# Attention in pairs of query tiles: the last quarter of a pair's products in the next step, raw loads issued by GpSimd, the addition behind the low parts

**Profiler page.** The page is one execution under the profiler, slowest core; times in us unless marked ns, Lnnn a source line. Parts: engine busy times, 40 slices in busy tenths (PEclk is TensorE's granted clock), DMA queues, the critical chain, the costliest instruction groups (busy, mean ns, idle before and its releaser), DMA issues. The chain is left out here.

```text
span 1156.9 us, 19637 instructions
## 1 busy us (share of the span) xinstructions
PE 955.5 (83%) x5700; PEld 730.3 (63%) x5700; DVE 956.9 (83%) x1705; ACT 718.6 (62%) x969; POOL 363.9 (31%) x404
## 2 busy tenths in 40 slices
PE   3847888988989898898989889898987668999990
PEld 2635676766767666676766666676765646777760
DVE  6468798988989887898989889988997469888885
ACT  1445677876867877687678677767886232444440
POOL 3150114311611331151224115121511313177760
PEclk8977899989989998998999899999999667999996
DMA  9968999998999899999989999998999496033327
GB/s 157 149 180 143 184 177 171 195 182 160 195 185 192 163 176 185 174 178 193 184 160 188 189 176 174 197 185 160 195 175 194 112 276 244 28 98 101 103 82 234
DMA packets 574779, 196.58 MB, mean 170 GB/s; under 512 B 543184, under 2 KB 566416, under 8 KB 574480
## 3 DMA queue, kind: packets, MB, share of 16 engines
q1 hardware_dynamic: 565776, 171.94, 74.1%
q0 software_dynamic: 8960, 24.13, 10.1%
HBM read 51.32 MB, written 14.68 MB: 57 GB/s over the span
## 5 line engine op out<-in xcount | busy, mean ns | idle before, releaser
L668 DVE CUSTOM_DVE_ANT_0 pr<-slot,mask 128x1024 f32<-128x1024 f32 x256 | 307.5, 1212 | 80.1 <-PE slot L499 63.0
L521 PE MATMUL po<-turned,v 128*128 128x256 f16 x1024 | 292.4, 286 | 86.4 <-DMA turned<-parts 76.5
L680 DVE SCALAR_TENSOR_TENSOR parts<-pr,parts 128x1024 f16<-128x1024 f32 x256 | 346.4, 1394 | 7.9 <-ACT parts L584 7.7
L573 ACT ACTIVATE pr<-pr,nbias 128x2048 f32<-128x2048 f32 x128 | 256.3, 2003 | 73.4 <-DVE nbias L673 64.7
L522 PE MATMUL po<-turned,v 128*128 128x256 f16 x1024 | 290.0, 283 | 0.0
L523 PE MATMUL po<-turned,v 128*128 128x256 f16 x1024 | 289.3, 282 | 0.0
L584 ACT ACTIVATE parts<-pr 128x1024 f16<-128x1024 f32 x256 | 257.4, 1048 | 40.1 <-DMA turned<-parts 34.8
L405 POOL TENSOR_TENSOR xacc<-xacc,y 128x512 f32<-128x512 f32 x64 | 99.5, 1554 | 471.8 <-ACT y L596 471.8
L498 PE MATMUL slot<-kh,q 128*128 128x512 f32 x512 | 226.3, 442 | 15.1 <-DMA kl<-kl 10.3
L521 PEld LDWEIGHTS po<-turned,v 128*128 128x128 bf16 x1024 | 103.8, 101 | 176.1 <-issue 151.5
L499 PE MATMUL slot<-kl,q 128*128 128x512 f32 x512 | 209.6, 409 | 0.0
(11 more groups left out here) (169 smaller groups left out, 1275.2 us busy)
## 6 DMA issues: line engine op xcount, KB each, us to landing
w<-in_L_ffn_expert_w_dram SPq DMA_DIRECT2D x16, 384.0 KB, 10.6
mask<-in_adj_dram POOLq DMA_DIRECT2D x4, 1024.0 KB, 29.0
v_all<-turned SPq DMA_DIRECT2D x4, 1024.0 KB, 10.4
turned<-parts SPq DMA_TRANSPOSE x256, 4.5
raw_v<-v_all SPq DMA_DIRECT2D x7, 512.0 KB, 3.9
kh<-kh POOLq DMA_DIRECT2D x14, 256.0 KB, 3.0
kl<-kl POOLq DMA_DIRECT2D x14, 256.0 KB, 2.9
w<-in_L_ffn_expert_w_dram SPq DMA_DIRECT2D x16, 192.0 KB, 10.9
```

Of the source, the lines that this page charges most:

```text
L521: pe.matmul(o, two, high, start=(kt == 0), stop=False)
L573: act.activation(pr[:, i, :], pr[:, i, :], ACT.Exp, bias=nbias[:, i:i + 1], scale=EXP_SCALE, accum_out=rsum[:, m % 2, j:j + 1]).then_inc(s ...
L668: dve.tensor_tensor_reduce(pr[:, i, cols], slots[k % NS][:, :], mask[:, qt, cols], 1.0, -3.0e38, ALU.add, ALU.max, mx[:, i, half:half + 1] ...
L680: dve.scalar_tensor_tensor(parts[:, u % 4, 1, :], pr[:, (2 * m + j) % 4, cols], LIFT, parts[:, u % 4, 0, :], ALU.mult, ALU.subtract).then_ ...
```

**Starting point.**

| quantity | value |
|---|---|
| time, median of 3 runs (lowest to highest) | 1155.63 us (1154.76 to 1156.75) |
| profiled execution, its own time | 1158.65 us |
| profiled execution, span | 1156.9 us |
| busy in the whole span: TensorE, VectorE, ScalarE, GpSimd | 955.5, 956.9, 718.6, 363.9 us |
| busy from 160 to 880 us (720 us): TensorE, VectorE, ScalarE, GpSimd | 629.52, 637.77, 544.41, 209.85 us |
| same stretch: granted clock, DMA share, bytes | 0.95, 0.96, 181 GB/s |
| low parts (L680), 256 of them: mean, shortest, median | 1394, 1210, 1218 ns |
| addition on GpSimd (L405), 64 of them: mean, shortest | 1554, 1258 ns |

**Task.**

```python
# _layernorm(x), then attention over 8 heads with an adjacency mask, then experts
keys = jnp.einsum('nj,hjk->hnk', node_matrix, Wks)       # node_matrix 2048 x 256, keys 64 wide
queries = jnp.einsum('nj,hjk->hnk', node_matrix, Wqs)
values = jnp.einsum('nj,hjk->hnk', node_matrix, Wvs)
atts = jnp.einsum('hqk,hmk->hqm', queries, keys) / key_dim ** 0.5
atts = atts - 1e+16 * (1.0 - adj)[None, :, :]
atts = jax.nn.softmax(atts, axis=-1)
return jnp.einsum('hqm,hmk,hko->qo', atts, values, Wo)
...
x = x + _L0_gnn_ref(_layernorm(x, axis=-1), adj, L0_gnn_Wks, L0_gnn_Wqs, L0_gnn_Wvs, L0_gnn_Wo)
x = x + _L0_ffn_ref(_layernorm(x, axis=-1)[None], ...)[0]   # 16 experts, top 2, and a shared one
```

**Patch.** The sixteen products of a pair were all issued in one step. Now twelve are issued in that step, beginning after the second half of scores instead of the first, and the last four (`tail`) in the step after, behind its first half of scores, or ahead of it in the first step of a head. The plans of ScalarE and VectorE put E one place later, and ScalarE puts W later. The raw loads of the next head's weights and values are issued by GpSimd instead of SyncE, on semaphores that the first, still SyncE's, loads no longer share. The refill of the values is spread over two steps, and GpSimd's addition follows refill and key copies and waits until both low parts of the step's first tile (number 4n+2) are written.

```diff
--- before.py
+++ after.py
@@ -103,6 +103,7 @@
         s_lnh = sem("s_lnh")
         s_lnl = sem("s_lnl")
         s_rawqk = sem("s_rawqk")
+        s_rawqk_first = sem("s_rawqk_first")
         s_rawwv = sem("s_rawwv")
         s_wv = sem("s_wv")
         s_vall = sem("s_vall")
@@ -112,6 +113,7 @@
         s_v = sem("s_v")
         s_v_used = sem("s_v_used")
         s_rawo = sem("s_rawo")
+        s_rawo_first = sem("s_rawo_first")
         s_wqk = sem("s_wqk")
         s_wo = sem("s_wo")
         s_wqk_used = sem("s_wqk_used")
@@ -148,7 +150,8 @@
 
 
             s = [("S", j, half) for j in range(2) for half in range(2)] if n < LAST else []
-            pv = [("PV", kt) for kt in range(NT)] if 2 <= n < LAST + 2 else []
+            pv = [("PV", n - 2, kt) for kt in range(NT - QT)] if 2 <= n < LAST + 2 else []
+            tail = [("PV", n - 3, kt) for kt in range(NT - QT, NT)] if n >= 3 else []
             w = [("W",)] if n >= 3 else []
             if n == 0:
                 out_, t = [("K", 0), ("K", 1)], 0
@@ -160,12 +163,12 @@
             if n == 1:
                 return s
             if n >= LAST:
-                return pv[:8] + w + pv[8:]
+                return tail + pv + w
             if last_pair(n):
-                return s[:1] + pv[:4] + s[1:2] + pv[4:8] + w + s[2:3] + pv[8:12] + [("K", 0)] + s[3:] + pv[12:] + [("K", 1)]
+                return s[:1] + tail + s[1:2] + pv[:4] + s[2:3] + pv[4:8] + w + [("K", 0)] + s[3:] + pv[8:] + [("K", 1)]
             if n % PAIRS == 0:
-                return s[:1] + pv[:8] + w + s[1:2] + pv[8:12] + s[2:3] + pv[12:] + s[3:]
-            return s[:1] + pv[:4] + s[1:2] + pv[4:8] + w + s[2:3] + pv[8:12] + s[3:] + pv[12:]
+                return tail + s[:1] + pv[:8] + s[1:2] + w + s[2:3] + pv[8:] + s[3:]
+            return s[:1] + tail + s[1:2] + pv[:4] + s[2:3] + pv[4:8] + w + s[3:] + pv[8:]
 
         def scalar_plan(n):
 
@@ -180,8 +183,8 @@
                 return x_[0] + h_[0] + x_[1] + h_[1]
             e, w = ([("E",)], [("W",)]) if n >= 3 else ([], [])
             if last_pair(n):
-                return x_[0] + e + h_[0] + w + ks[:1] + x_[1] + ks[1:] + h_[1]
-            return x_[0] + e + h_[0] + w + x_[1] + h_[1]
+                return x_[0] + h_[0][:1] + e + h_[0][1:] + w + ks[:1] + x_[1] + ks[1:] + h_[1]
+            return x_[0] + h_[0][:1] + e + h_[0][1:] + x_[1] + w + h_[1]
 
         def vector_plan(n):
 
@@ -197,7 +200,7 @@
                 return s[:2] + low[0] + r + [("M", 2)] + s[2:] + [("M", 2)] + low[1]
             if n == 2:
                 return s[:2] + low[0] + r + [("M", 3)] + s[2:] + [("M", 3)] + low[1]
-            return s[:1] + e + s[1:2] + low[0] + r + s[2:3] + ks[:1] + s[3:] + ks[1:] + low[1]
+            return s[:2] + e + low[0] + r + s[2:3] + ks[:1] + s[3:] + ks[1:] + low[1]
 
         SLOT, HI = {}, {}
         for n in range(LAST + 3):
@@ -238,15 +241,15 @@
         early = pr[:, :, :].rearrange("p a n -> p (a n)").rearrange("p (t d) -> p t d", d=D)
         wv_raw = pr[:, 3, N - J * H * DK:N]
 
-        def load_qk(eng, h):
+        def load_qk(eng, h, loaded):
             for s_, w in enumerate((Wqs, Wks)):
                 src = w[bass.ds(h, 1), :, :].rearrange("a (j p) k -> p (a j) k", p=P)
-                eng.dma_start(raw_qk[:, :, s_, :], src).then_inc(s_rawqk, 16)
-
-        def load_wo(eng, h):
+                eng.dma_start(raw_qk[:, :, s_, :], src).then_inc(loaded, 16)
+
+        def load_wo(eng, h, loaded):
             for half in range(2):
                 eng.dma_start(raw_o[half * DK:(half + 1) * DK, :],
-                              Wo[bass.ds(h, 1), :, :].rearrange("a k d -> (a k) d")).then_inc(s_rawo, 16)
+                              Wo[bass.ds(h, 1), :, :].rearrange("a k d -> (a k) d")).then_inc(loaded, 16)
 
         def load_v(eng, h):
             eng.dma_start(raw_v[:, :, :], v_all[bass.ds(h, 1), :, :].rearrange("a p (t k) -> (a p) t k", k=DK)).then_inc(s_rawv, 16)
@@ -261,11 +264,11 @@
             for g in range(NT // TC):
                 sp.dma_start(xacc[:, g * TC:(g + 1) * TC, :],
                              x[g * TC * P:(g + 1) * TC * P, :].rearrange("(t p) d -> p t d", p=P)).then_inc(s_x[g], 16)
-            load_qk(sp, 0)
+            load_qk(sp, 0, s_rawqk_first)
             for h in range(H):
                 sp.dma_start(wv_raw.rearrange("p (j h k) -> p j h k", j=J, h=H)[:, :, h, :],
                              Wvs[h].rearrange("(j p) k -> p j k", p=P)).then_inc(s_rawwv, 16)
-            load_wo(sp, 0)
+            load_wo(sp, 0, s_rawo_first)
             for a in range(2):
                 sp.wait_ge(s_hi, 2 * a + 1)
                 copy_k(sp, kh, a, s_copied_first[a])
@@ -295,19 +298,8 @@
                     for half in range(2):
                         if 0 <= m < LAST:
                             turn(m, j, half, off)
-                if 3 <= n < LAST:
-                    if c == 3 and h < H - 1:
-                        sp.wait_ge(s_wqk, 2 * (h + 1) + off["head2"])
-                        sp.sem_inc(s_sync_tick)
-                        load_qk(sp, h + 1 + off["head"])
-                        sp.wait_ge(s_v, 16 * (h + 1) + off["v"])
-                        sp.sem_inc(s_sync_tick)
-                        load_v(sp, h + 1 + off["head"])
-                        sp.wait_ge(s_wo, 2 * (h + 1) + off["head2"])
-                        sp.sem_inc(s_sync_tick)
-                        load_wo(sp, h + 1 + off["head"])
-
-            attention(sp, step, ("half_tile", "pair", "head", "head2", "v"))
+
+            attention(sp, step, ("half_tile", "pair"))
 
         @block.gpsimd
         def _(pool):
@@ -337,10 +329,10 @@
                 pool.tensor_tensor(low, raw, f32(high), ALU.subtract).then_inc(done, 1)
 
             def split_qk(h, off):
-                split(wh[:, :, :, :], wl[:, :, :, :], raw_qk[:, :, :, :], s_rawqk, (h + 1) * 32 + off["wo"], s_wqk, 2 * h + off["head2"])
+                split(wh[:, :, :, :], wl[:, :, :, :], raw_qk[:, :, :, :], *((s_rawqk_first, 32) if h == 0 else (s_rawqk, h * 32 + off["wo"])), s_wqk, 2 * h + off["head2"])
 
             def split_wo(h, off):
-                split(woh[:, :], wol[:, :], raw_o[:, :], s_rawo, (h + 1) * 32 + off["wo"], s_wo, 2 * h + off["head2"])
+                split(woh[:, :], wol[:, :], raw_o[:, :], *((s_rawo_first, 32) if h == 0 else (s_rawo, h * 32 + off["wo"])), s_wo, 2 * h + off["head2"])
 
             def split_v(part, raw, before):
 
@@ -377,33 +369,27 @@
                     pool.wait_ge(s_v, 4 * part)
                 split_v(part, v_stage[:, 0, ts, :], 4 * part)
 
+            pool.wait_ge(s_vstored, 16 * (NT // TC))
+
             def step(n, off):
                 c, h = n % PAIRS, n // PAIRS
-                def refill(parts_):
-                    if c == 1 and PAIRS <= n < LAST:
-                        for part in parts_:
-                            if part in (0, 2):
-                                pool.wait_ge(s_v_used, 2 * (h - 1) + part // 2 + 1 + off["head2"])
-                            else:
-                                pool.wait_ge((s_pv_half, s_pv)[part // 2], PAIRS * h + off["pair"])
-                            if part == 0:
-                                pool.sem_inc(s_pool_tick)
-                                pool.wait_ge(s_rawv, h * 16 + off["raw"])
-                            else:
-                                pool.sem_inc(s_pool_tick)
-                                pool.wait_ge(s_v, 16 * h + 4 * part + off["v"])
-                            pool.sem_inc(s_pool_tick)
-                            split_v(part, raw_v[:, part * QT:(part + 1) * QT, :], 16 * h + 4 * part + off["v"])
-
-                refill((0, 1))
-                if n >= 3:
-                    m = n - 3
-                    pool.wait_ge(s_y, 2 * m + 2 + off["tile"])
-                    if m > 0:
-                        pool.wait_ge(s_add, m + off["pair"])
-                    xt = xacc[:, m % PAIRS * 2:m % PAIRS * 2 + 2, :]
-                    pool.tensor_tensor(xt, xt, y[:, :, :], ALU.add).then_inc(s_add, 1)
-                refill((2, 3))
+
+                def refill(part):
+                    if part in (0, 2):
+                        pool.wait_ge(s_v_used, 2 * (h - 1) + part // 2 + 1 + off["head2"])
+                    else:
+                        pool.wait_ge((s_pv_half, s_pv)[part // 2], PAIRS * h + off["pair"])
+                    pool.sem_inc(s_pool_tick)
+                    if part == 0:
+                        pool.wait_ge(s_rawv, h * 16 + off["raw"])
+                    else:
+                        pool.wait_ge(s_v, 16 * h + 4 * part + off["v"])
+                    pool.sem_inc(s_pool_tick)
+                    split_v(part, raw_v[:, part * QT:(part + 1) * QT, :], 16 * h + 4 * part + off["v"])
+
+                if c in (1, 2) and PAIRS <= n < LAST:
+                    for part in (2 * c - 2, 2 * c - 1):
+                        refill(part)
```

(24 more changed lines are left out.)

**Predicted.** The prediction took VectorE to set the pace, with waits caused by TensorE's order. About 25 us of waits plus 20 us of low parts, less 8 us, made 37 us gained: 1119 us, between 1090 and 1152.

**After the run.** New time over old: 0.9552, so faster.

The changed kernel takes 1104.50 us (median of four runs, 1102.31 to 1107.80) against 1156.19 us before (four runs, 1154.76 to 1159.12): the ratio is 0.9552, with a 95% interval of 0.9519 to 0.9585, or 51.7 us less. The profiled execution has a span of 1104.3 us.

What follows compares the result with a forecast made beforehand.

Steps and rivals of the forecast that it cites:

- The sum: Whole kernel: 45 us from shorter waits and low parts, less 8 us, gives 37 us gained.
- Step 1: VectorE's waits for TensorE, roughly 8 us a head: 3 to 4 come back over seven heads, about 25 us.
- Step 2: Long waits come once a head, behind raw loads (4.43 us); at its start the tail fills the copied-keys wait.
- Step 3: SyncE's queue: the raw loads leave it, easing the once-a-head wait behind them (4.43 us at 549.58), within the 25 us.
- Step 4: GpSimd's addition starts behind VectorE's low parts instead of meeting them; perhaps 20 us of the low parts' 45 us goes.
- Step 5: DMA keeps a pair from going under about 10.2 us and some gain becomes waits for transposes: 8 us off.
- The other side: Second-half transposes wait for the moved tail: 1 us a pair over 61 pairs, ending at 1180 us; slower 0.12.

**Why the prediction was right, and where its steps missed.**

The forecast was 1119 us, between 1090 and 1152, and the measured time is 1104.5 us: faster, as forecast, and inside the range, with a gain of 51.7 us against 37.

**The main cause** is the new order: a pair's products start later, their last quarter runs in the next step, and the split of the result (E), the scaled projection y and the refill of the values move with them. Alone, with the addition free and the loads on SyncE, it took the kernel from 1155.35 to 1120.00 us, 35 of the 52 us. And without it the other parts gained nothing: with the old plans of TensorE, ScalarE and VectorE and everything else changed the kernel took 1166.80 us against 1156.10 for the kernel before. Before the change TensorE stood 76.5 us for turned weights, and VectorE 63.0 us for TensorE's scores behind them; with the new order alone these are 38.4 and 30.3 us, with the whole change 26.4 and 21.7 us. The order also takes GpSimd's addition off part of VectorE's low parts, 19.3 us of VectorE's work. That work alone is not the cause: with only y scaled later in the old order the low parts lost 33.6 us and the kernel 7.4. How much of the 35 us belongs to the later products, and how much to E and the refill, was not run. TensorE's granted clock went up with it, from 0.95 to 0.98 between 160 and 830 us; no run tells what that gave.

**The sum.** The forecast added 25 us of waits and 20 us of low parts and took 8 off for new waits. In the profiles these are 41.3 us (VectorE's waits for scores, 63.0 to 21.7), 33.8 us and 20.9 us. All three were too small, the two gains by 30 us together and the deduction by 13; that the errors partly cancel, so that the time came inside the range, is luck. The direction and the two mechanisms, slack for TensorE's reads and the addition off the low parts, were right.

**Step 1, the waits: VectorE would get back 25 us of its waits for TensorE, by some 2 us more slack at each read and the raw loads out of SyncE's queue.** The cause was half right, the size too small: 41.3 us came back, and none of it by the loads. The slack at a read was not measured by itself.

**Step 2, the waits were placed once a head, at its start and behind the raw loads.** That was half right, and at a head's start for another reason than the one given, that the tail fills the wait for the copied keys. TensorE stood only 8.2 us in 7 times for them before, from 160 to 830 us, and still 5.7 us in 7 times after. VectorE's wait for scores there, 2.99 us a head as a mean of six heads, stood behind the projection, for which TensorE waits for the split result: 2.64 us at 590.26 us, and VectorE behind it 2.86 us at 593.07 us. It is gone, but in the next pair VectorE now waits 2.15 us for scores where it waited 0.29, so the two pairs together took 31.34 us before (20.46 and 10.88) and 30.86 after. The pair behind the loads gained 2.10 us (14.72 to 12.62). Two thirds of the 7.5 us a head came from the other five pairs, 56.99 us together before and 52.05 after, mostly by the shorter low parts: one of them, in which VectorE waits for no other engine in either kernel, went from 11.16 to 10.07 us, and the 1.09 us are what a pair of low parts took longer beside the addition.

**Step 3, the raw loads would no longer hold up SyncE's queue.** That was wrong as a cause. With the loads put back on SyncE alone the kernel took 1105.13 us against 1104.50, and the pair behind them 12.48 us against 12.62. Around the loads of one head the transposes landed after 7.1 us in the median with GpSimd issuing the loads, and after 4.7 with SyncE issuing them, where they waited behind the loads instead. It is the order that shortened this pair, from 14.72 us.

**Step 4, the addition off the low parts: 20 us.** The low parts lost 33.8 us (1394 to 1259 ns each); the term was too small, and it was put down to the wait alone. The new order by itself took 19.3 us of it (327.1 us of low parts with the order alone, against 346.4), since the projection is scaled later and the addition then falls beside the mask additions in most pairs. The wait for the low parts brought the rest and holds the addition there in every pair: without it the changed kernel took 1121.99 us, 17.5 us more. What is left of the collisions (a mean of 1259 against a median of 1217 ns) is the refill: in six heads of the timeline every lengthened low part ran beside one of its operations, and none beside the addition.

The Trainium skill (SBUF — State Buffer, section Who interferes with whom) says that a VectorE instruction with two SBUF inputs contends with a GpSimd instruction that reads SBUF, and that one with at most one SBUF input, outside the two-port modes, does not. The traces agree: the low parts, with two, grow from 2.35 to 3.44 us a pair of them beside the addition, and the mask additions, with one, took 1.20 and 1.22 us beside it.

**Step 5, 8 us taken off, since the DMA would not let a pair go under 10.2 us and some of the gain would turn into waits for transposes.** The floor did not bind. Plain pairs take 10.05 to 10.10 us, with VectorE busy 9.85 of 10 us and the DMA moving 212 GB/s, so 10.2 us, worked out from a stretch of 215 GB/s, was too strict. The waits did come, and larger: VectorE's idle time ahead of the low parts, behind transposes, went from 7.9 to 28.8 us. From 160 to 830 us it is 14.2 us, all of it behind the raw loads, once a head.

**The other side, transposes that wait for the moved tail.** It did not happen: in the changed kernel SyncE's queue waited for TensorE's products 1.9 us in 6 times, from 160 to 830 us, and 82.2 us for VectorE's low parts.

The two parts are not additive, and this is what the forecast did not see. With y later alone, the low parts lost 33.6 us and the kernel 7.4; in the new order the last 14.5 us off them were worth 17.5. Once the addition is off the low parts, plain pairs need 10.1 instead of 11.2 us. In the old order VectorE then meets the long pairs sooner and waits there: with y later alone its waits between 160 and 830 us went from 55.9 to 62.7 us for scores and from 14.4 to 26.1 us for ScalarE's part of the new keys, and TensorE stood 83.5 us for turned weights in the whole span, against 76.5. That shorter pairs leave the transposes less time is how these rows are read here; no run shows it by itself.

**What to carry to other kernels.**

Where a stage's pace is one engine's and its input comes through a queue with few microseconds of slack, widen the slack first: here, shortening that engine's work by 34 to 38 us gave 7 us or none in the old order, and in the order in which the consumer reads its operands later the last 14.5 us counted in full. Place a GpSimd operation that reads SBUF beside VectorE operations with an operand in PSUM, and pin it there with a wait, but see that nothing long stands ahead of it whose delay its producer feels. Before moving transfers to another issuing engine, ask what they share with the transfers that wait for them: here it gained nothing.

**What the runs showed of the hardware that was not expected.**

A DMA transpose of 128 x 2048 values of 16 bits landed after 4.4 to 5.0 us in a full stretch, at 212 GB/s, but after up to 9.6 us where the raw loads (512 KB of values, and the weights) ran beside it from another queue. Four of them fitted into a pair of 10.05 us. And the loads cost the same whether they stood ahead of the transposes in one queue or ran beside them from another: 12.48 and 12.62 us for the pair behind them, 95.6 and 95.5 us for a head.
